# The first recurrence of a four-layer kernel: kept and added term of the state multiplied separately, next layer's products in TensorE's gaps

## The chip, the cores and the metric

The kernel runs on one core of a Trainium2 chip. The metric is the device time of one execution in microseconds; less is better. The time of the kernel before is the median of three runs.

## What is computed

Four layers follow one another on x of 8 sequences (B) of 256 tokens (T) with 256 channels (D), each with a residual: x = x + layer(x). The change touches the first; the second layer's products and vector work are woven into the first one's time loop.

```python
# layer 0, a gated recurrence over the 256 tokens; v* are terms of the condition vector
z = sigmoid(x_t @ W_z + h @ U_z + vz)
r = sigmoid(x_t @ W_r + h @ U_r + vr)
hh = tanh(x_t @ W + (r * h) @ U + vh)
h = (1 - z) * h + z * hh
# layer 1: forget, input and candidate products of all tokens, a normalisation, scans over time
# layer 2: a second recurrence;  layer 3: a mixture of four experts and a shared one
```

## The kernel before

**Data.** A state of 8 sequences by 256 channels stands as 128 partitions by 16 columns (K = 2 halves of 8). Every float32 matrix product is made of float16 parts: weights times 64 split in high and low (U0h, U0l), operands in high and low too, and three products high*high, low*high, high*low. For the 256x256 matrix of one gate this is 8 products with the high state (two blocks m, two halves k, two weight parts) and 4 with the low state, each with 8 columns (`gate_products`, the instruction at L316).

**Chunks.** The 256 steps run in 32 chunks of CH = 8 (`chunk0(t0, c)` on each engine; u is the step in the chunk). The x-part of the gates for a whole chunk stands in PSUM before the chunk begins: `project0` (6 products of 64 columns, at L294) for one gate and block, `condition0` (products of 128 columns with a scaled identity, at L361) for the condition terms. They are issued one chunk ahead. RZH are their banks, R, Z, H the 16 columns of one step. The recurrent products add to them.

**Layer 1 inside the loop.** In chunk c >= 1, `project1(n)`, 6 products of 64 columns at L294, gives one of layer 1's six blocks for the chunk before, at u = n + 1. ScalarE takes it in step n + 2 with `gate1`; the other element work of layer 1 lies on VectorE in `between(u, place, t0, c)`: place 0 is after z's use and ahead of the wait for tanh, place 1 after the new state. It also holds `split_low`, which splits later layers' weights, streamed in through `stage`.

**A step.** The order on each engine is written by hand, with one semaphore for each edge. TensorE: R with the high state (hs16), R with the low one (hl_), Z with both, `project0`, H with rh high, H with rh low, `condition0`, `project1`. ScalarE: sigmoid of R, sigmoid of Z, tanh of H, then other work. VectorE: rhh and rh32 (r*h in float16 and float32), rhl, then (1-z)*h into one slot of `fma_ab`, place 0, then two scans `fma` (L775), each over 32 elements, that compute z*hh + (1-z)*h as float16 and as float32, then the low part hl_ (L906), the addition of the state to X (L908) and place 1.

After the loop a tail finishes layer 1 for the last two chunks, with layer 2's recurrence and the experts behind it.

## Time and profile before

| | |
|---|---|
| time, median of 3 runs | 1219.52 us (1218.51 to 1219.69) |
| the profiled execution | 1219.43 us, span 1217.7 us |
| TensorE products (PE) | 1101.9 us, 90% of the span, 24190 instructions |
| VectorE (DVE) | 968.5 us, 80%, 5033 |
| ScalarE (ACT) | 621.2 us, 51%, 3092 |
| first recurrence | 14.3 to 572.7 us |

PE stands for TensorE's products, PEld for its weight loads; every product has one load. Products are pipelined and their recorded durations contain their latency, so busy shares of PE overstate how full it is; the distance from one start to the next tells its pace. The views used below are the waits (who waited for whom), the timeline (start, duration, engine, line, operation; consecutive instructions of one kind are one row with their count, in brackets the idle time before), the groups by line, and windows of time.

### The profile page before, as it was taken

The page shows a single profiled execution, that of the slowest core. Times are in us where ns is not written, and L with a number is a line of the kernel's source. Part 1 is how long each engine was busy: PE and PEld are TensorE (multiplying, and loading weights), DVE is VectorE, ACT ScalarE, POOL GpSimd, SP SyncE. Part 2 cuts the span into 40 slices and gives each one's busy share as a digit, 9 for nine tenths or more (in the row PEclk, how much of TensorE's full clock was granted, in tenths as well). Part 3 has the DMA queues.
Part 4 walks back from the last instruction along what each step waited for, and adds up shares of the span by engine and source line. Part 5 has one row for each costly group of instructions (what it writes and reads, how often), then busy time and mean ns, then how long its engine had stood idle before and what let it go on. Part 6 is the DMA issues. An engine that isn't in the chain of part 4 may idle for free.

```text
span 1217.7 us, 57652 instructions
## 1 busy us (share of the span) xinstructions
PE 1101.9 (90%) x24190; PEld 995.9 (82%) x24190; DVE 968.5 (80%) x5033; ACT 621.2 (51%) x3092; POOL 0.2 (0%) x4
## 2 busy tenths in 40 slices
PE   6888888898889888987479999999999999999997
PEld 6777777787778777876368899899889899999986
DVE  6688888888888888888878887877878777777778
ACT  3444444444444444444246666666666666666674
POOL 0000000000000000000000000000000000000000
PEclk9999999999999999999999999999999999999998
DMA  6010011001101110100000000000000000000002
GB/s 205 16 29 25 20 29 29 19 27 29 29 16 29 29 29 16 29 24 24 2 2 4 3 3 3 3 3 3 3 3 3 3 3 3 3 3 3 3 3 70
DMA packets 10452, 23.90 MB, mean 20 GB/s; under 512 B 1992, under 2 KB 4688, under 8 KB 10192
## 3 DMA queue, kind: packets, MB, share of 16 engines
q1 hardware_dynamic: 9760, 20.14, 5.7%
q8 instruction: 189, 3.10, 1.1%
q14 instruction: 71, 0.58, 0.2%
q10 hardware_dynamic: 432, 0.08, 0.0%
HBM read 18.12 MB, written 2.10 MB: 17 GB/s over the span
## 4 chain that ended last, share of the span: by engine, by line
PE 79%; DVE 12%; ACT 5%; issue 3%; DMA 0%; ACTq 0%; DVEq 0%
PE bank L316 27%; PE bank L479 15%; PE bank L488 14%; PE bank L294 9%; PE bank L449 6%; PE bank L443 6%; DVE hs L775 4%; ACT pre L621 4%; ACT gr L610 1%; DVE rh_hi L892 1%; DVE X L1197 1%; DVE X L967 1%; PE bank L361 1%; DVE fg_sum L1017 0%; DVE early L1054 0%
## 5 line engine op out<-in xcount | busy, mean ns | idle before, releaser
L479 PE MATMUL bank<-early,Sh 128*128 128x128 f16 x2272 | 233.8, 220 | 4.6 <-DVE early L997 4.6
L488 PE MATMUL bank<-Sh,early 128*128 128x256 f16 x1136 | 231.3, 273 | 5.0 <-DVE early L1054 4.9
L316 PE MATMUL bank<-hs,early 128*128 128x8 f16 x4080 | 186.5, 169 | 53.9 <-DVE hs L775 51.2
L316 PEld LDWEIGHTS bank<-hs,early 128*128 128x128 f16 x4080 | 148.7, 105 | 94.3 <-DVE hs L775 89.3
L479 PE MATMUL bank<-early,Sl 128*128 128x128 f16 x1136 | 204.7, 220 | 0.0
L479 PEld LDWEIGHTS bank<-early,Sh 128*128 128x128 f16 x2272 | 182.7, 98 | 6.7 <-DVE early L997 6.4
L687 ACT ACTIVATE early<-bank,eb1s 128x128 f32<-128x128 f32 x568 | 170.6, 356 | 10.3 <-PE bank L479 5.4
L443 PE MATMUL bank<-h_parts,Sl 128*128 128x8 f16 x3072 | 152.0, 167 | 19.8 <-DVE h_parts L1033 19.4
L443 PEld LDWEIGHTS bank<-h_parts,Sl 128*128 128x128 f16 x3072 | 119.0, 97 | 50.9 <-DVE h_parts L1033 38.0
L488 PE MATMUL bank<-Sl,early 128*128 128x256 f16 x568 | 155.3, 273 | 0.0
L659 ACT ACTIVATE stage<-fg_sum 128x32 f32<-128x32 f32 x256 | 59.3, 231 | 164.8 <-DVE fg_sum L1017 164.7
L316 PE MATMUL bank<-h_parts,early 128*128 128x8 f16 x2040 | 132.1, 170 | 0.0
L610 ACT ACTIVATE gr<-bank 128x16 f32<-128x16 f32 x256 | 46.8, 183 | 163.8 <-PE bank L316 162.5
L449 PE MATMUL bank<-h_parts,Sh 128*128 128x16 f16 x3072 | 129.7, 170 | 0.0
L488 PEld LDWEIGHTS bank<-Sh,early 128*128 128x128 f16 x1136 | 111.4, 98 | 15.9 <-DVE early L1054 5.8
L1054 DVE TENSOR_TENSOR early<-early 128x256 f16<-128x256 f32 (+1 forms) x256 | 114.2, 447 | 1.3 <-ACT early L700 1.2
L621 ACT ACTIVATE pre<-bank 128x16 f32<-128x16 f32 x256 | 47.4, 185 | 128.3 <-PE bank L316 128.3
L479 PEld LDWEIGHTS bank<-early,Sl 128*128 128x128 f16 x1136 | 111.6, 98 | 0.2
L449 PEld LDWEIGHTS bank<-h_parts,Sh 128*128 128x128 f16 x3072 | 107.6, 97 | 0.0
L316 PE MATMUL bank<-rh_hi,early 128*128 128x8 f16 x2040 | 95.9, 170 | 11.7 <-DVE rh_hi L892 11.7
L1017 DVE TENSOR_REDUCE fg_sum<-bank 128x32 f32<-128x64 f32 x256 | 57.5, 225 | 57.8 <-PE bank L449 43.0
L316 PEld LDWEIGHTS bank<-h_parts,early 128*128 128x128 f16 x2040 | 94.2, 106 | 8.8
(148 smaller groups left out, 2317.6 us busy)
## 6 DMA issues: line engine op xcount, KB each, us to landing
stage<-in_split SPq DMA_DIRECT2D x32, 384.0 KB, 3.2
out<-rows_last SPq DMA_DIRECT2D x16, 128.0 KB, 2.4
X<-in_xT SPq DMA_DIRECT2D x3, 512.0 KB, 11.7
pre<-in_c SPq DMA_DIRECT2D x1, 768.0 KB, 4.5
pre<-in_w SPq DMA_DIRECT2D x1, 768.0 KB, 6.6
pre<-in_u SPq DMA_DIRECT2D x1, 768.0 KB, 7.9
early<-in_eb SPq DMA_DIRECT2D x1, 640.0 KB, 3.9
X<-in_xT SPq DMA_DIRECT2D x1, 384.0 KB, 9.4
```

The source lines that it names most:

```text
L294: last = nc.tensor.matmul(out_, w[:, k, cols], parts[:, h, k, :].rearrange("p (t b) -> p t b", b=B), start=start and k == 0 and n == 0, st ...
L316: last = nc.tensor.matmul(psum[:, m, :], w[:, gate, k, m * P:(m + 1) * P], a[:, k * B:(k + 1) * B], start=False, stop=False, skip_group_ch ...
L443: nc.tensor.matmul(psum[:, (gate % 2) * K + m, 0, :], gate_at(Sl, WR[gate])[:, k, m * P:(m + 1) * P], hh_[:, k * B:(k + 1) * B], start=Fal ...
L449: last = nc.tensor.matmul(psum[:, (gate % 2) * K + m], gate_at(Sh, WR[gate])[:, k, m * P:(m + 1) * P], h_parts[:, :, k * B:(k + 1) * B], s ...
L479: last = nc.tensor.matmul(out_, w[:, m, cols], x[:, h, k, :], start=k == 0 and n == 0, stop=k == K - 1 and n == 2)
L488: last = nc.tensor.matmul(acc, part[:, t % 2, j, :], w[:, m, f * D:(f + 1) * D], start=f == 0 and n == 0, stop=False, skip_group_check=True)
L610: nc.scalar.activation(gr[:, :], R, ACT.Sigmoid, scale=UNSCALE).then_inc(r_sig, 1)
L621: nc.scalar.activation(fma_ab[:, :, 0], H, ACT.Tanh, scale=UNSCALE).then_inc(hh_tanh, 1)
L659: nc.scalar.activation(cell_add[:, :, 0::3], gates[:, 1, :, None].broadcast_to([P, K * B, 2]), ACT.Tanh, scale=UNSCALE / 4)
L687: last = nc.scalar.activation(G[:, t % 2, j, :], bank[t % 2][:, j * TC:(j + 1) * TC], ACT.Gelu_apprx_tanh, bias=eb1s[:, m * FC + f:m * FC ...
L1017: return nc.vector.tensor_reduce(gates[:, :, :], psum[c][:, u].rearrange("p g h b -> p g b h"), AX_X, ALU.add)
L1054: nc.vector.tensor_tensor(Gl[:, t % 2, 0:n, :], G[:, t % 2, 0:n, :], Gh[:, t % 2, 0:n, :], ALU.subtract)\
```

## The change

1. The state is not formed before it is multiplied. With h' = kept + added, kept = (1-z)*h and added = z*hh, VectorE makes float16 high and low parts of both; TensorE multiplies kept for R and Z of the next step (24 products of 8 columns) behind H, and added (24 products) where the state's stood. The float32 state is made by one addition. Scans, `fma_m`, `fma_ab` and `hs16` are gone.
2. `project1(n)` is cut in two: its first three products stand between the high and low H products of step n + 1, the others between the high and low R products of step n + 2.
3. `condition0` is cut in two, at u = 0 and u = 7, in the place where the other steps have `project0`.
4. The state is added to X one step later (`add_state`), and the pieces of `between` are moved between places; `normal` is cut in two halves, and part of what the last chunk left to do is done behind the loop.

```diff
@@ -354,9 +358,9 @@
                                             start=k == 0, stop=k == K - 1)
             last.then_inc(v_psum, 1)
-            def condition0(c, g, start=True):
-                for h in range(2):
+            def condition0(c, g, halves=range(2), start=True):
+                for h in halves:
                     v = v0_parts[:, h:h + 1, g * K * B:(g + 1) * K * B]
                     last = nc.tensor.matmul(bank[2 * g + c % 2][:, 0:CC * K].rearrange("p (t n) -> p t n", t=CH), I64[:, :],
                                             v.broadcast_to([P, CH, K * B]), start=start and h == 0, stop=False,
...
@@ -378,32 +382,45 @@
                 for u in range(CH):
                     t = t0 + u
                     R, Z, H = (RZH[c % 2][g][:, u] for g in range(3))
-                    h16 = hs16[:, :, 1]
                     begun = c == 0 and u == 0
                     if c == 0 and u == 1:
                         pe.wait_ge(u0_ready, 3)
                     if not begun:
-                        pe.wait_ge(h_hi_ready, t + 1)
-                        gate_products(R, U0h, U0l, h16, 0, "hi")
-                        pe.wait_ge(h_lo_ready, t + 1)
+                        pe.wait_ge(added_hi_ready, t)
+                        gate_products(R, U0h, U0l, hh_, 0, "hi")
+                        if c >= 1 and 2 <= u <= 3 * K + 1:
+                            project1(u - 2, products=PRODUCTS[3:])
+                        pe.wait_ge(added_lo_ready, t)
                         gate_products(R, U0h, U0l, hl_, 0, "lo").then_inc(r_psum, 1)
-                        gate_products(Z, U0h, U0l, h16, 1, "hi")
+                        gate_products(Z, U0h, U0l, hh_, 1, "hi")
                         gate_products(Z, U0h, U0l, hl_, 1, "lo").then_inc(z_psum, 1)
-                    ahead = c < T // CH - 1
-                    if ahead and 1 <= u <= 3 * K:
-                        project0(c + 1, (u - 1) // K, (u - 1) % K)
+                    if c < T // CH - 1:
+                        if u == 0:
+                            for g in range(3):
+                                condition0(c + 1, g, halves=(0,))
+                        elif u <= 3 * K:
+                            project0(c + 1, (u - 1) // K, (u - 1) % K)
+                        else:
+                            for g in range(3):
+                                condition0(c + 1, g, halves=(1,))
                     if not begun:
                         pe.wait_ge(rh_hi_ready, t + 1)
                         gate_products(H, U0h, U0l, rhh, 2, "hi")
+                        if c >= 1 and 1 <= u <= 3 * K:
+                            if c == 1 and u == 1:
+                                pe.wait_ge(stage_free, W1_PIECES)
+                            project1(u - 1, products=PRODUCTS[:3])
                         pe.wait_ge(rh_lo_ready, t + 1)
                         gate_products(H, U0h, U0l, rhl, 2, "lo").then_inc(hh_psum, 1)
-                    if ahead and u < 2:
-                        for g in ((0, 1), (2,))[u]:
-                            condition0(c + 1, g)
-                    if c >= 1 and 1 <= u <= 3 * K:
-                        if c == 1 and u == 1:
-                            pe.wait_ge(stage_free, W1_PIECES)
-                        project1(u - 1)
+                    if not begun and t + 1 < T:
+                        R, Z = (RZH[(c + (u + 1) // CH) % 2][g][:, (u + 1) % CH] for g in range(2))
+                        pe.wait_ge(kept_hi_ready, t + 1)
+                        gate_products(R, U0h, U0l, kept_hi, 0, "hi")
+                        gate_products(Z, U0h, U0l, kept_hi, 1, "hi")
+                        pe.wait_ge(kept_lo_ready, t + 1)
+                        gate_products(R, U0h, U0l, kept_lo, 0, "lo")
+                        gate_products(Z, U0h, U0l, kept_lo, 1, "lo")
             pe.wait_ge(x0_ready, 1)
             for g in range(3):
...
@@ -609,7 +626,7 @@
                     act.wait_ge(r_psum, t + 1)
                     nc.scalar.activation(gr[:, :], R, ACT.Sigmoid, scale=UNSCALE).then_inc(r_sig, 1)
                     act.wait_ge(z_psum, t + 1)
-                    nc.scalar.activation(fma_m[:, :, 1], Z, ACT.Sigmoid, scale=UNSCALE).then_inc(z_sig, 1)
+                    nc.scalar.activation(gz[:, :], Z, ACT.Sigmoid, scale=UNSCALE).then_inc(z_sig, 1)
                     if u == 0 and c >= 1:
                         act.wait_ge(x1_added, t0)
                         x1_high(t0 - CH)
...
@@ -618,7 +635,7 @@
                             act.wait_ge(in_x[0], 16)
                         x0_high(t0 + 2 * CH, c)
                     act.wait_ge(hh_psum, t + 1)
-                    nc.scalar.activation(fma_ab[:, :, 0], H, ACT.Tanh, scale=UNSCALE).then_inc(hh_tanh, 1)
+                    nc.scalar.activation(h_new, H, ACT.Tanh, scale=UNSCALE).then_inc(hh_tanh, 1)
                     if c >= 1 and u >= 2:
                         if c == 1 and u == 2:
                             act.wait_ge(in_late, IN_LATE)
...
@@ -771,11 +785,6 @@
             dve.wait_ge(in_u0, 16)
             low_parts(U0l, U0h, stage_u0, u0_hi, u0_ready)
-            def fma(out_):
-                return nc.vector.tensor_tensor_scan(out_, flat3(fma_m), flat3(fma_ab), 0.0,
-                                                    ALU.mult, ALU.add)
             def x1_lo(t):
                 return nc.vector.tensor_tensor(x1_parts[:, 1], X[:, :, bass.ds(t * B, CC)], x1_parts[:, 0], ALU.subtract)
...
@@ -785,8 +794,9 @@
             def gate_inverse(k):
                 return nc.vector.reciprocal(sum_c[:, k, :], sum_c[:, k, :])
-            def normal():
-                return nc.vector.tensor_tensor(norm_fi, fi_c, sum_c[:, None, :, :].broadcast_to([P, 2, K, CC]), ALU.mult)
+            def normal(ks=slice(0, K)):
+                return nc.vector.tensor_tensor(norm_fi[:, :, ks], fi_c[:, :, ks],
+                                               sum_c[:, None, ks, :].broadcast_to([P, 2, len(range(K)[ks]), CC]), ALU.mult)
             by_b = lambda ap: ap.rearrange("p k (t b) -> p k b t", b=B)
...
@@ -834,80 +844,83 @@
                 nc.vector.scalar_tensor_tensor(lo, stage[:, unit, j % 3 * PIECE:(j % 3 + 1) * PIECE], piece_scale(n), hi,
                                                ALU.mult, ALU.subtract).then_inc(stage_free, 1)
+            def add_state(t, h):
+                xs = X[:, :, bass.ds(t * B, B)]
+                return nc.vector.tensor_tensor(xs, xs, halves(h), ALU.add).then_inc(x1_added, 1)
             def between(u, place, t0, c):
                 x1, gates, tail, ahead = c >= 1, c >= 1, c >= 2, c < T // CH - 2
                 if place == 0:
+                    if u == 0 and x1:
+                        dve.wait_ge(x1_hi_ready, t0)
+                        x1_lo(t0 - CH)
                     if u == 1 and tail:
-                        normal()
+                        normal(slice(1, K))
                     if u == 2 and tail:
                         new_info()
+                    if u == 3 and ahead:
+                        dve.wait_ge(x0_hi_ready, t0 + CH)
+                        x0_lo(t0 + 2 * CH, c)
+                    if u == 4 and tail:
+                        add_decay(t0 - 2 * CH)
+                    if u == 5 and gates:
+                        gate_sum(0)
+                    if u == 5 and tail:
+                        chunk_product((t0 - CH) // CH)
+                    if u == 6 and gates:
+                        normal(slice(0, 1))
+                    if u == 7 and tail:
+                        kept_to_end(t0 - 2 * CH)
+                else:
+                    if u == 0 and tail:
+                        gate_inverse(1)
+                    if u == 1 and c >= 3:
+                        decay_carry()
+                    if u == 2 and tail:
+                        kept_carry()
                     if u == 3 and tail:
                         decay_scan()
                     if u == 4 and tail:
                         suffix_scan()
-                    if u == 5 and tail:
-                        kept_scan()
-                    if u == 6 and gates:
-                        gate_sum(1)
-                    if u == 6 and tail:
-                        decay_carry()
-                else:
-                    if u == 0 and x1:
-                        dve.wait_ge(x1_hi_ready, t0)
-                        x1_lo(t0 - CH)
-                    if u == 2 and ahead:
-                        dve.wait_ge(x0_hi_ready, t0 + CH)
-                        x0_lo(t0 + 2 * CH, c)
-                    if u == 2 and tail:
-                        kept_carry()
-                    if u == 3 and tail:
-                        add_decay(t0 - 2 * CH)
-                    if u == 4 and gates:
-                        gate_sum(0)
-                    if u == 4 and tail:
-                        chunk_product((t0 - CH) // CH)
                     if u == 5 and gates:
                         gate_inverse(0)
-                    if u == 6 and gates:
-                        gate_inverse(1)
-                    if u == 7 and tail:
-                        kept_to_end(t0 - 2 * CH)
+                    if u == 6 and tail:
+                        kept_scan()
+                    if u == 7 and gates:
+                        gate_sum(1)
                 for j, n in enumerate(chunk_pieces(t0, c)):
                     if LO_PLACES(c)[j] == (u, place):
                         split_low(n, t0, c, j)
-                if c >= 2:
-                    for j, n in enumerate(chunk_pieces(t0 - CH, c - 1)):
-                        if LO_PLACES(c - 1)[j] == (u + CH, place):
-                            split_low(n, t0 - CH, c - 1, j)
             def chunk0(t0, c):
                 for u in range(CH):
                     t = t0 + u
-                    h, new = hs32[:, u % 2, :, 1], hs32[:, (u + 1) % 2]
+                    h, new = hs32[:, u % 2], hs32[:, (u + 1) % 2]
+                    dve.wait_ge(h_32_ready, t + 1)
                     dve.wait_ge(r_sig, t + 1)
                     nc.vector.tensor_tensor(rhh[:, :], gr[:, :], h, ALU.mult).then_inc(rh_hi_ready, 1)
                     nc.vector.tensor_tensor(rh32, gr[:, :], h, ALU.mult).then_inc(rh_32_ready, 1)
+                    if t:
+                        add_state(t - 1, h)
                     dve.wait_ge(rh_32_ready, t + 1)
                     nc.vector.tensor_tensor(rhl[:, :], rh32, rhh[:, :], ALU.subtract).then_inc(rh_lo_ready, 1)
                     dve.wait_ge(z_sig, t + 1)
-                    nc.vector.scalar_tensor_tensor(fma_ab[:, :, 1], fma_m[:, :, 1], 1.0, h, ALU.subtract, ALU.mult,
-                                                   reverse0=True).then_inc(zh_ready, 1)
+                    for dst, signal in ((kept_hi, kept_hi_ready), (h_kept, kept_32_ready)):
+                        nc.vector.scalar_tensor_tensor(dst, gz[:, :], 1.0, h, ALU.subtract, ALU.mult, reverse0=True)\
+                            .then_inc(signal, 1)
+                    dve.wait_ge(kept_32_ready, t + 1)
+                    nc.vector.tensor_tensor(kept_lo, h_kept, kept_hi, ALU.subtract).then_inc(kept_lo_ready, 1)
                     between(u, 0, t0, c)
                     dve.wait_ge(hh_tanh, t + 1)
-                    dve.wait_ge(zh_ready, t + 1)
-                    fma(flat3(hs16[:, :, :])).then_inc(h_hi_ready, 1)
-                    fma(flat3(new)).then_inc(h_32_ready, 1)
-                    dve.wait_ge(h_32_ready, t + 2)
-                    nc.vector.tensor_tensor(hl_, new[:, :, 1], hs16[:, :, 1], ALU.subtract).then_inc(h_lo_ready, 1)
-                    xs = X[:, :, bass.ds(t * B, B)]
-                    nc.vector.tensor_tensor(xs, xs, halves(new[:, :, 1]), ALU.add).then_inc(x1_added, 1)
-                    if u == CH - 1:
-                        dve.wait_ge(x1_added, t + 1)
+                    nc.vector.tensor_tensor(hh_, gz[:, :], h_new, ALU.mult).then_inc(added_hi_ready, 1)
+                    nc.vector.tensor_tensor(h_added, gz[:, :], h_new, ALU.mult).then_inc(added_32_ready, 1)
+                    dve.wait_ge(added_32_ready, t + 1)
+                    nc.vector.tensor_tensor(hl_, h_added, hh_, ALU.subtract).then_inc(added_lo_ready, 1)
+                    nc.vector.tensor_tensor(new, h_added, h_kept, ALU.add).then_inc(h_32_ready, 1)
                     between(u, 1, t0, c)
             for c in range(2):
@@ -925,6 +938,11 @@
                 decay_scan()
                 then_wait(kept_scan())
+            dve.wait_ge(h_32_ready, T + 1)
+            add_state(T - 1, hs32[:, T % 2])
+            decay_carry()
+            dve.wait_ge(x1_added, T)
+            then_wait(gate_inverse(1))
             normal().then_inc(last_norm, 1)
             dve.wait_ge(last_norm, 1)
             dve.wait_ge(last_gates, 1)
```

Left out of it: buffers and semaphores of the new terms (`kept_parts` float16, `h_new`, `h_kept`, `h_added` float32), `project` and `project1` with a list of products to issue (`PRODUCTS` is the six of them in order), and `split_low`'s places, now place 1 of steps 1, 2 and 7.

## Rows read from the trace of the kernel before

**Rows 1.** The waits from 60 to 560 us: total, times, longest.

```profile
ACT gr L610 <- PE bank L316: 143.8, 228, 0.7
```

**Rows 2.** The scans of L775: durations in ns, first and last start in us.

```profile
L775 DVE TENSOR_TENSOR_SCAN pre<-pre x256: 199/201/203, 14.5 to 572.7; 128x32 f32<-128x32 f32 x128
```

**Rows 3.** Timeline of the weight loads, step u = 3: start, duration in us.

```profile
404.37 0.29 PEld L316 LDWEIGHTS bank<-hs,early 128*128 128x128 f16 x8 [0.35 <-DVE hs L775]
404.70 0.18 PEld L316 LDWEIGHTS bank<-h_parts,early 128*128 128x128 f16 x4
404.81 0.29 PEld L316 LDWEIGHTS bank<-hs,early 128*128 128x128 f16 x8
...
405.13 0.34 PEld L294 LDWEIGHTS bank<-x_parts,early 128*128 128x128 f16 x6
405.46 0.29 PEld L316 LDWEIGHTS bank<-rh_hi,early 128*128 128x128 f16 x8
405.76 0.19 PEld L316 LDWEIGHTS bank<-rh_lo,early 128*128 128x128 f16 x4
405.86 0.34 PEld L294 LDWEIGHTS bank<-pre,early 128*128 128x128 f16 x6
```

**Rows 4.** Timeline of ScalarE, the same step.

```profile
405.01 0.18 ACT L610 ACTIVATE gr<-bank 128x16 f32<-128x16 f32 x1 [0.33 <-PE bank L316]
405.33 0.19 ACT L612 ACTIVATE pre<-bank 128x16 f32<-128x16 f32 x1
406.07 0.18 ACT L621 ACTIVATE pre<-bank 128x16 f32<-128x16 f32 x1 [0.55 <-PE bank L316]
```

**Rows 5.** Timeline of VectorE, the same step.

```profile
404.10 0.22 DVE L775 TENSOR_TENSOR_SCAN hs<-pre 128x32 f16<-128x32 f32 x1 [0.20 <-ACT pre L621]
404.24 0.20 DVE L775 TENSOR_TENSOR_SCAN pre<-pre 128x32 f32<-128x32 f32 x1
404.47 0.18 DVE L906 TENSOR_TENSOR h_parts<-pre,hs 128x16 f16<-128x16 f32 x1
...
405.23 0.18 DVE L892 TENSOR_TENSOR rh_hi<-gr,pre 128x16 f16<-128x16 f32 x1 [0.19 <-ACT gr L610]
...
405.53 0.17 DVE L895 TENSOR_TENSOR rh_lo<-pre,rh_hi 128x16 f16<-128x16 f32 x1
405.62 0.17 DVE L898 SCALAR_TENSOR_TENSOR pre<-pre 128x16 f32<-128x16 f32 x1
```

**Rows 6.** Timeline of the weight loads behind the first recurrence.

```profile
574.68 1.94 PEld L294 LDWEIGHTS bank<-pre,early 128*128 128x128 f16 x36 [2.44 <-DVE pre L780]
```

**Rows 7.** Windows: bounds, length, PE busy and count, clock, DMA share, GB/s.

```profile
100.00:560.00 460.00, 408.35 (x9602) 1.00 0.09 25
640.00:1190.00 550.00, 544.58 (x11435) 1.00 0.01 4
```

**Rows 8.** Groups by line, 100 to 560 and 640 to 1190 us: busy us, mean ns.

```profile
L294 PE MATMUL bank<-pre,early 128*128 128x64 f16 x942 | 76.8, 238 | 0.0
L294 PE MATMUL bank<-x_parts,early 128*128 128x64 f16 x936 | 75.1, 237 | 0.0
...
L294 PE MATMUL bank<-x_parts,Sh 128*128 128x64 f16 x672 | 56.3, 192 | 0.0
```

**Rows 9.** Timeline of TensorE's products in the second recurrence.

```profile
1001.02 0.19 PE L294 MATMUL bank<-x_parts,Sh 128*128 128x64 f16 x1
...
1001.19 0.22 PE L479 MATMUL bank<-early,Sh 128*128 128x128 f16 x1
```

**Rows 10.** Groups by line from 60 to 560 us: count, busy us, mean ns.

```profile
L786 DVE RECIPROCAL pre<-pre 128x64 f32<-128x64 f32 x58 | 31.6, 545 | 0.0
...
L827 DVE TENSOR_TENSOR X<-X,pre 128x128 f32<-128x128 f32 x28 | 10.9, 388 | 0.0
```

**Rows 11.** Timeline of VectorE at the end of the recurrence.

```profile
572.58 0.23 DVE L775 TENSOR_TENSOR_SCAN hs<-pre 128x32 f16<-128x32 f32 x1 [0.16 <-ACT pre L621]
...
573.47 0.42 DVE L789 TENSOR_TENSOR pre<-pre 128x256 f32<-128x256 f32 x1
```

More of the change, by code:

```diff
@@ L148, in build @@
         gr, gz = sb("gr", [P, K * B]), sb("gz", [P, K * B])
-        fma_m, fma_ab = (temp(2 * K * B).rearrange("p (j s) -> p j s", s=2) for _ in range(2))
+        h_new, h_kept, h_added = (temp(K * B) for _ in range(3))
         cell_mul, cell_add, cells = (stage[:, 0, n * 4 * K * B:(n + 1) * 4 * K * B].rearrange("p (j s) -> p j s", s=4)
@@ L156, in build @@
         fg_sum, o_sum = sb("fg_sum", [P, 2 * K, B]), sb("o_sum", [P, K, B])
-        hs32, hs16 = temp(4 * K * B).rearrange("p (i j s) -> p i j s", i=2, s=2), sb("hs16", [P, K * B, 2], F16)
+        hs32, kept_parts = temp(2 * K * B).rearrange("p (i j) -> p i j", i=2), sb("kept_parts", [P, 2, K * B], F16)
+        kept_hi, kept_lo = kept_parts[:, 0, :], kept_parts[:, 1, :]
         h32 = stage[:, 1, 0:CH * K * B].rearrange("p (k n) -> p k n", k=K)
@@ L194, in build @@
         rh_hi_ready, rh_32_ready, rh_lo_ready = sem("rh_hi_ready"), sem("rh_32_ready"), sem("rh_lo_ready")
-        h_hi_ready, h_32_ready, h_lo_ready = sem("h_hi_ready"), sem("h_32_ready"), sem("h_lo_ready")
-        zh_ready, x1_added = sem("zh_ready"), sem("x1_added")
+        added_hi_ready, added_32_ready, added_lo_ready = sem("added_hi_ready"), sem("added_32_ready"), sem("added_lo_ready")
+        kept_hi_ready, kept_32_ready, kept_lo_ready = sem("kept_hi_ready"), sem("kept_32_ready"), sem("kept_lo_ready")
+        h_32_ready, x1_added = sem("h_32_ready"), sem("x1_added")
         last_info, x0_hi_ready, x1_hi_ready = sem("last_info"), sem("x0_hi_ready"), sem("x1_hi_ready")
@@ L244, in build @@
         HI_STEPS = lambda c: (0, 1, 2, 3, 4, 5) if c == 0 else (0, 1, 5)
-        LO_PLACES = lambda c: tuple((u, 0) for u in range(1, 7)) if c == 0 else ((1, 1), (7, 0), (CH, 0))
+        LO_PLACES = lambda c: tuple((u, 1) for u in (range(1, 7) if c == 0 else (1, 2, 7)))
         @block.sync
@@ L286, in routed_rows, with project @@
             return flat3(rows_last[:, bass.ds(t0, TS), :])
-        def project(out_, wh, wl, m, parts, start):
+        PRODUCTS = [(k, n) for k in range(K) for n in range(3)]
+        def project(out_, wh, wl, m, parts, start, products=PRODUCTS):
             cols = slice(m * P, (m + 1) * P)
-            for k in range(K):
-                for n, (w, h) in enumerate(((wh, 0), (wl, 0), (wh, 1))):
-                    last = nc.tensor.matmul(out_, w[:, k, cols], parts[:, h, k, :].rearrange("p (t b) -> p t b", b=B),
-                                            start=start and k == 0 and n == 0, stop=False, skip_group_check=True)
+            for k, n in products:
+                w, h = ((wh, 0), (wl, 0), (wh, 1))[n]
+                last = nc.tensor.matmul(out_, w[:, k, cols], parts[:, h, k, :].rearrange("p (t b) -> p t b", b=B),
+                                        start=start and k == 0 and n == 0, stop=False, skip_group_check=True)
             return last
@@ L368, in project0, with project1 @@
                 project(RZH[c % 2][g][:, :, m, :], W0h[:, g], W0l[:, g], m, x_parts[:, c % 2], start=start)
-            def project1(n, psum=P1 * K * 2):
+            def project1(n, psum=P1 * K * 2, products=PRODUCTS):
                 g, m = L1_ORDER[n]
-                return project(psum[n], W1h[:, g], W1l[:, g], m, x1_parts, start=True)
+                return project(psum[n], W1h[:, g], W1l[:, g], m, x1_parts, start=True, products=products)
             def chunk0(t0, c):
@@ L726, in _ @@
             nc.vector.memset(eps[:, :], EPS)
-            nc.vector.memset(fma_m, 0.0)
             for t in (decay_m, decay_a, info, kept, one_first, chunk_f, chunk_one):
@@ L735, in _ @@
             nc.vector.memset(hs32, 0.0).then_inc(h_32_ready, 1)
-            nc.vector.memset(hs16[:, :, :], 0.0).then_inc(h_hi_ready, 1)
-            nc.vector.memset(hl_, 0.0).then_inc(h_lo_ready, 1)
             def x0_hi(t, c):
```

## The prediction

> **What bounds the kernel now.** I read the list of waits first, then one step of the recurrence engine by engine in the timeline, then the costs of single instruction groups, and last the pace of TensorE's products in two stages. In the list of waits the reader is to see that ScalarE's sigmoid waits for TensorE's products in most steps [rows 1]: the stage is a chain that runs round the engines. The state update's scan ran 256 times from 14.3 to 572.7 us [rows 2], so a step takes (572.7 - 14.5) / 255 = 2.189 us, and this stage is 558 us of the span of 1217.7.
>
> Step u = 3 of one chunk shows the chain; each start below is read from [rows 3 to 5]. Scan at 404.10, first R product with the high state 0.27 later (404.37), first R product with the low state 0.33 later (404.70), sigmoid of r 0.31 later (405.01), rh_hi on VectorE 0.22 later (405.23), first H product 0.23 later (405.46), low H products 0.30 later (405.76), tanh 0.31 later (406.07), the next scan another 0.22 later (taken as from gr to rh_hi). The sum is 2.19, the measured step, so every other thing in the step lies beside this chain. Whatever keeps R's or H's last products, the two activations or the two VectorE products waiting costs its full length; all else costs nothing until its cover is used up.
>
> **TensorE's paces.** Twelve Z products with 8 columns take from 404.81 to 405.13: 0.0267 us each [rows 3]. Products with 64 columns take 0.053 each: 36 weight loads in 1.94 us, of which the last is 0.10 to 0.13, are (1.94 - 0.1) / 35 [rows 6]. With these the step before holds 36 x 0.0267 + 12 x 0.053 = 1.60 us of TensorE's slots in 2.19.
>
> The pace of 0.053 is the lower of TensorE's two clock levels, 1.2 GHz, though the clock column prints 1.00 for both stages [rows 7]. The rows that tell it: the same instruction (L294, 64 columns) takes 237 or 238 ns between 100 and 560 us and 192 ns after 640 us [rows 8], and there six 64-column products and then the next one of another kind start from 1001.02 to 1001.19, 0.028 each [rows 9]. The column's 1.00 for the first stage is therefore not what I count with. The Trainium skill's page TensorE: Matmul & The Clock Gate, section Part 1, says that the throttled level is the default and that activity releases it, and warns that trace events of this clock can be unreliable; the durations here agree.
>
> **The change, part by part.**
>
> *State split into kept and added.* The scan over 32 elements becomes a plain product over 16. Its own start to the first R product is then like rh_hi to the first H product, 0.23 instead of 0.27. The second half, made from product, 32-bit product and subtraction, is the pattern rh_hi to low H products: 405.76 - 405.23 = 0.53 [rows 3, 5], against 404.70 - 404.10 = 0.60 now. That saves 0.07 us per step on the chain. Over 255 steps it alone is 18 us.
>
> *Kept products.* Each step gets 24 more products with 8 columns (16 high, 8 low): 24 x 0.0267 = 0.64. They stand after the four low H products. From the first low H product to the next step's first R product the chain needs 0.31 + 0.22 + 0.23 = 0.76; TensorE has 28 x 0.0267 = 0.75 to do. They are covered, by 0.01. The cover is the wait for tanh and the added product; if it is gone each 0.01 costs 2.5 us in all. Before, 64-column products of the next layer lay in this place (405.86, 0.34 us [rows 3]); this is why they are moved.
>
> *Next layer's products into the gaps.* In steps 1 to 6 of a chunk three of them stand between the high and low H products, and in steps 2 to 7 three between the high and low R products. The distance from first high to first low product is 0.30 by the chain; the eight high ones take 8 x 0.0267 = 0.21. The room is 0.087, the three products take 3 x 0.053 = 0.16. So each insertion delays the chain by 0.073. A lower bound: loads run ahead of products (the six loads at 405.86 last 0.34 with the last one's 0.10 included, so they were issued at 0.048 and the first ones faster), and if one 8-column slot is won back by this, the delay is 0.05. An upper bound is the full 0.16 less nothing but rounding in the room, 0.08. I take 0.073, because the 36-run with its 0.053 is the same instruction.
>
> The five steps 2 to 6 get two insertions: -0.07 + 0.146 = +0.076 each. Steps 1 and 7 get one: +0.003 each. Step 0 gets none: -0.07. A chunk is 5 x 0.076 + 2 x 0.003 - 0.07 = +0.316. TensorE alone gives a floor for the five: 60 x 0.0267 + 12 x 0.053 = 2.24, against 2.19 now, so even with free insertions they would not get shorter. 2.24 lies 0.03 below the chain's 2.266.
>
> *Condition products.* They move from behind H to the place of project0 in steps 0 and 7. Three products with 128 columns are taken as six with 64, 0.32, where 0.76 - 16 x 0.0267 = 0.33 is free. Nothing.
>
> *VectorE.* Three more instructions in a step. By the pattern of rh_hi, the kept terms start at +0.39, +0.48 and +0.69 after rh_hi (0.30 for a waited subtraction, 0.09 for one behind another [rows 5]), the spare piece at +0.78. The added product is due at 0.23 + 0.30 + 0.31 + 0.22 = +1.06, or +1.13 with an insertion. The longest piece there, add_decay, records 0.39 [rows 10]; starts follow about 0.08 before the recorded end [rows 5], so it is out at +1.09 in step 4, where 1.13 is due. The pieces behind the new state start at +0.48 of 1.06, and the reciprocal of 0.55 [rows 10] ends at 1.03. All are hidden, with 0.03 to spare. In step 0 ScalarE's high part of x1 now waits for the addition that follows rh_hi; it has the time until tanh. If a piece is late, rh_hi or the added product, and all behind them, move with it.
>
> *The ends.* Chunk 0 has no next layer: seven steps at -0.07 are -0.5. After the last step normal() started 0.89 after the last scan (572.58 to 573.47 [rows 11]). Now the state's sum, the addition to X, a reciprocal of 0.55 and the waits lie ahead: about 0.4 + 0.2 + 0.2 + 0.7 = 1.5. That is +0.6, on the path since the next layer's low part follows it. Bounds +0.3 and +0.8.
>
> **Sum.** 31 x 0.316 = 9.8, -0.5, +0.6: +9.9 us. The profiled execution took 1219.43 (its span 1217.7 and 1.7 around it), the median is 1219.52. I forecast 1229.4, that is 0.8% slower.
>
> **Rivals.**
>
> *The clock rises (25%), the one on the other side.* TensorE's slots fill 1.60 / 2.19 = 73% now and would fill 2.24 / 2.27, nearly all, in five of eight steps. If that lifts it to 2.4 GHz in the recurrence, three 64-column products take 3 x 0.028 = 0.085, inside the room of 0.087: the insertions are free, and 255 x -0.07 + 0.6 = -17 gives 1202; the last of four products ending some 0.005 earlier twice a step gives 1 or 2 us more: 1200 or 1201. For it: the later stage stays at the upper level with TensorE 99% busy (544.58 of 550 us [rows 7]). Against it: the 36 products that follow each other from 574.68 on keep the lower pace to their end [rows 6], and the added products are short ones: a full step moves 60 x 8 + 12 x 64 = 1248 columns where it moved 1056. It decides as soon as the level stays up in more than a third of the stage. The Trainium skill's page on TensorE (same part) lets steady work raise the clock, which would be this case; its section Back-to-back issue gap gives all products of up to 64 columns one gap of about 25 ns, by which three would fit the room and the time would be about 1202. [...]
>
> *The insertions cost less at the lower clock (12%).* With 0.05 each, the five steps are +0.03 by the chain but TensorE's floor holds them at +0.05; with -0.02 twice and -0.07 a chunk is +0.14, in all +4.4: 1224. With 0.03 more won, it ends near no change.
>
> *A queue is late (8%).* TensorE has 0.01 of room behind H and two waits more per step; VectorE has 0.03. If either lacks 0.03 to 0.05 in most steps, 248 x 0.03 to 0.05 is 7 to 12 us on top: 1237 to 1242.
>
> **How the numbers follow.** Forecast 55% at 1229, with its own range of 1223 to 1236 from the bounds of the insertion and the ends. The range of 8 in 10 takes in the clock case: 1199 to 1236. A measurement of this kernel can tell about 0.2%, 2.4 us: faster 27% (the clock case and a little of a mixture), within it 4%, slower 69%.
>
> **What would show it.** Right: steps 2 to 6 at 2.26 to 2.27 us, step 0 at 2.12, a start-to-start from first high to first low product of 0.37 in steps with an insertion, L294 still at 237 ns before 570 us, TensorE's idle time before its products nearly gone. The waits of TensorE for the state's scan should vanish and the added product follow tanh by 0.22. Wrong by the clock: L294 at 192 ns in the recurrence and all steps near 2.1. Wrong by a queue: kept products still running when the added product is ready, or rh_hi starting more than 0.22 after the sigmoid.

## The result and the profile after

The changed kernel takes 1249.3 us, the kernel before 1219.6: 1.0245 times as long, with an interval of 1.0232 to 1.0258. The profiled execution took 1249.95, its span is 1248.2. The direction was forecast, the size was not: 1229.4 was said, with a range of 1199 to 1236.

The same step u = 3 as in [rows 3 to 5], now one chunk later. TensorE's weight loads:

```profile
405.95 0.29 PEld L320 LDWEIGHTS bank<-h_parts,early 128*128 128x128 f16 x8
406.16 0.18 PEld L298 LDWEIGHTS bank<-pre,early 128*128 128x128 f16 x3
406.27 0.56 PEld L320 LDWEIGHTS bank<-h_parts,early 128*128 128x128 f16 x16
406.75 0.34 PEld L298 LDWEIGHTS bank<-x_parts,early 128*128 128x128 f16 x6
407.15 0.29 PEld L320 LDWEIGHTS bank<-rh_hi,early 128*128 128x128 f16 x8
407.36 0.18 PEld L298 LDWEIGHTS bank<-pre,early 128*128 128x128 f16 x3
407.47 0.24 PEld L320 LDWEIGHTS bank<-rh_lo,early 128*128 128x128 f16 x4
407.63 0.72 PEld L320 LDWEIGHTS bank<-kept_parts,early 128*128 128x128 f16 x24
408.28 0.29 PEld L320 LDWEIGHTS bank<-h_parts,early 128*128 128x128 f16 x8
```

ScalarE (L627 sigmoid of R, L629 of Z, L638 tanh):

```profile
406.63 0.18 ACT L627 ACTIVATE gr<-bank 128x16 f32<-128x16 f32 x1 [0.33 <-PE bank L320]
406.95 0.18 ACT L629 ACTIVATE gz<-bank 128x16 f32<-128x16 f32 x1
407.83 0.19 ACT L638 ACTIVATE pre<-bank 128x16 f32<-128x16 f32 x1 [0.70 <-PE bank L320]
...
408.97 0.18 ACT L627 ACTIVATE gr<-bank 128x16 f32<-128x16 f32 x1 [0.75 <-PE bank L320]
```

VectorE (L919 the added product, L922 its low part, L904 rh_hi, L909 rh_lo):

```profile
405.72 0.18 DVE L919 TENSOR_TENSOR h_parts<-gz,pre 128x16 f16<-128x16 f32 x1
...
406.01 0.18 DVE L922 TENSOR_TENSOR h_parts<-pre,h_parts 128x16 f16<-128x16 f32 x1
...
406.92 0.17 DVE L904 TENSOR_TENSOR rh_hi<-gr,pre 128x16 f16<-128x16 f32 x1 [0.21 <-ACT gr L627]
...
407.21 0.17 DVE L909 TENSOR_TENSOR rh_lo<-pre,rh_hi 128x16 f16<-128x16 f32 x1
...
408.05 0.18 DVE L919 TENSOR_TENSOR h_parts<-gz,pre 128x16 f16<-128x16 f32 x1
```

Follow the chain round: added product 405.72, first R product 405.95 (0.23), sigmoid 406.63 (0.68, where it was 0.64), rh_hi 406.92, first H product 407.15 (0.23), tanh 407.83 (0.68, where it was 0.61), next added product 408.05 (0.22). That is 2.33 us. One link was not in the forecast: from the sigmoid's start to rh_hi it is 0.29 here, 0.28 in the neighbours, where it was 0.22 [rows 4, 5]. It is there in every step, also in the short ones. From sigmoid to sigmoid the steps with both insertions take 2.33 us, six intervals in a chunk, the two others 2.17; a chunk is 18.33 us against 17.51.

The sign that was forecast for an insertion, 0.37 from the first high to the first low H product, is there. The loads above show 0.32, as they run ahead of their products; the products themselves start 0.37 apart here, and 0.36 to 0.37 in 181 of 255 steps:

```profile
407.15 0.38 PE L320 MATMUL bank<-rh_hi,early 128*128 128x8 f16 x8
...
407.52 0.28 PE L320 MATMUL bank<-rh_lo,early 128*128 128x8 f16 x4
```

The clock stayed where it was, and TensorE's products now fill the recurrence. First the L298 products' shortest, median and longest duration in ns, from 100 to 560 us, then the window (bounds, length, PE busy and count, clock, DMA share, GB/s); against [rows 7, 8] the duration is the same and the idle time is gone:

```profile
L298 PE MATMUL bank<-pre,early x900: 214/239/243, 100.6 to 559.2; 128*128 128x64 f16 x180
```

```profile
100.00:560.00 460.00, 459.44 (x13969) 1.00 0.10 26
```

Where the 30.5 us of span came from: the start lies 1.6 later (first sigmoid at 15.04 instead of 13.44, behind an input's landing; over the traces of all versions it lies between 13.4 and 16.4, so this is not put down to the change), 31 chunks at +0.83 are 25.7, nine late steps of 2.35 to 2.68 instead of their 2.33 or 2.17 some 1.8. The tail is next: against [rows 11], normal() starts 1.40 after the last added product, where it was 0.89 after the scan, +0.5. About 1 us is spread over what follows.

```profile
601.57 0.17 DVE L919 TENSOR_TENSOR h_parts<-gz,pre 128x16 f16<-128x16 f32 x1
...
602.97 0.42 DVE L798 TENSOR_TENSOR pre<-pre 128x256 f32<-128x256 f32 x1
```

### The profile page after: what moved, and what is told of

Its sections match the earlier page's. It is cut to its first block, busy times and chain, and to the rows that moved or that the text cites. A ratio compares the mean times of both kernels' runs of the same rounds, so it can differ in the third digit from the quotient of the medians.

```text
span 1248.2 us, 70638 instructions
## 1 busy us (share of the span) xinstructions
PE 1192.0 (95%) x30286; PEld 1120.8 (90%) x30286; DVE 1021.4 (82%) x5829; ACT 624.0 (50%) x3092; POOL 0.2 (0%) x4
## 4 chain that ended last, share of the span: by engine, by line
PE 90%; DVE 7%; ACT 1%; issue 1%; DMA 0%; ACTq 0%; DVEq 0%
PE bank L320 34%; PE bank L496 15%; PE bank L505 14%; PE bank L298 13%; PE bank L466 6%; PE bank L460 6%; PE bank L365 2%; DVE X L1215 1%; DVE X L985 1%; DVE fg_sum L1035 0%; DMA pre<-in_ident 0%; DVE early L1072 0%; DVE pre L980 0%; PE bank L356 0%; DVE stage L1045 0%
## 5 line engine op out<-in xcount | busy, mean ns | idle before, releaser
L320 PE MATMUL bank<-h_parts,early 128*128 128x8 f16 x6120 | 237.5, 169 | 0.7 <-DVE h_parts L919 0.7
L320 PEld LDWEIGHTS bank<-h_parts,early 128*128 128x128 f16 x6120 | 213.1, 106 | 1.3 <-issue 0.9
L320 PE MATMUL bank<-kept_parts,early 128*128 128x8 f16 x6096 | 198.4, 168 | 0.0
L320 PEld LDWEIGHTS bank<-kept_parts,early 128*128 128x128 f16 x6096 | 182.2, 104 | 0.0
L627 ACT ACTIVATE gr<-bank 128x16 f32<-128x16 f32 x256 | 46.8, 183 | 160.0 <-PE bank L320 157.0
L298 PE MATMUL bank<-pre,early 128*128 128x64 f16 x1152 | 121.6, 232 | 2.9 <-DVE pre L789 2.9
L638 ACT ACTIVATE pre<-bank 128x16 f32<-128x16 f32 x256 | 47.6, 186 | 151.4 <-PE bank L320 148.9
```

Source lines behind the costliest of these rows:

```text
L298: last = nc.tensor.matmul(out_, w[:, k, cols], parts[:, h, k, :].rearrange("p (t b) -> p t b", b=B), start=start and k == 0 and n == 0, st ...
L320: last = nc.tensor.matmul(psum[:, m, :], w[:, gate, k, m * P:(m + 1) * P], a[:, k * B:(k + 1) * B], start=False, stop=False, skip_group_ch ...
L627: nc.scalar.activation(gr[:, :], R, ACT.Sigmoid, scale=UNSCALE).then_inc(r_sig, 1)
L638: nc.scalar.activation(h_new, H, ACT.Tanh, scale=UNSCALE).then_inc(hh_tanh, 1)
```

## The experiments

### The wait ahead of rh_hi: e1, e2, e8

The change had put a wait for the float32 state ahead of the wait for the sigmoid. e1 exchanges the two in the changed kernel:

```diff
-                    dve.wait_ge(h_32_ready, t + 1)
                     dve.wait_ge(r_sig, t + 1)
+                    dve.wait_ge(h_32_ready, t + 1)
```

> The changed kernel with only the two waits ahead of rh_hi exchanged: first the wait for r's sigmoid (the late one), then the wait for the float32 state (long there). Theory 1 (the late signal was the second of two waits, and that costs rh_hi 0.06 us in each step): rh_hi starts 0.22 after the sigmoid again instead of 0.28, steps become 2.27 and 2.11 us, and the time falls by 255 x 0.06 = 15 us to 1234. Rival (rh_hi is late because VectorE's queue holds three more instructions a step, or because TensorE is full): it stays at 0.28 and the time at 1249.

Measured: 1230.7 us, 1.0080 (1.0065 to 1.0095) of before on the same chip (1220.7). VectorE and ScalarE of e1:

```profile
408.13 0.17 DVE L904 TENSOR_TENSOR rh_hi<-gr,pre 128x16 f16<-128x16 f32 x1
...
409.25 0.17 DVE L919 TENSOR_TENSOR h_parts<-gz,pre 128x16 f16<-128x16 f32 x1
```

```profile
407.91 0.18 ACT L627 ACTIVATE gr<-bank 128x16 f32<-128x16 f32 x1 [0.56 <-PE bank L320]
...
409.04 0.19 ACT L638 ACTIVATE pre<-bank 128x16 f32<-128x16 f32 x1 [0.42 <-PE bank L320]
...
410.16 0.18 ACT L627 ACTIVATE gr<-bank 128x16 f32<-128x16 f32 x1 [0.64 <-PE bank L320]
```

rh_hi is 0.22 behind the sigmoid again. Steps are 2.255 and 2.10 us, where they were 2.33 and 2.17. The order of two waits, nothing else, was 18.6 us by the two medians, 20 by their ratios to before (1.0245 and 1.0080; the two were not measured together). In the steps it is 0.07, or 0.075, over 255 of them, a little more than the 0.06 that I read from the rounded starts.

e2 and e8 each put the same wait into the kernel before, e2 ahead of the sigmoid's and e8 behind it (one of the two added lines each):

```diff
+                    dve.wait_ge(h_32_ready, t + 1)   # e2
                     dve.wait_ge(r_sig, t + 1)
+                    dve.wait_ge(h_32_ready, t + 1)   # e8
```

> The kernel before with one wait added: ahead of rh_hi and of the wait for r's sigmoid it waits for the float32 state of the step before, which is long there; nothing else is changed. Theory 1: rh_hi starts 0.28 instead of 0.22 after the sigmoid and the time rises by 255 x 0.06 = 15 us to 1235. Rival: a satisfied wait costs nothing, 1219.5; then the added instructions of the changed kernel are what makes its rh_hi late.

> The kernel before with the same wait added as in e2, but behind the wait for r's sigmoid instead of ahead of it. Theory 1 (it is the order that costs, not the number of waits): rh_hi starts 0.22 after the sigmoid as before and the time is 1219.5 to 1222. Rival (any second wait costs 0.06 to 0.07 a step): 1238 as e2.

Measured: e2 1239.2 us, 1.0153 (1.0136 to 1.0170); e8 1218.8 us, 1.0000 (0.9991 to 1.0009). A sigmoid and its rh_hi, in e2 (405.13 to 405.42) and in e8 (404.80 to 405.02), one fence for each engine:

```profile
405.13 0.18 ACT L610 ACTIVATE gr<-bank 128x16 f32<-128x16 f32 x1 [0.74 <-PE bank L316]
```

```profile
405.42 0.18 DVE L893 TENSOR_TENSOR rh_hi<-gr,pre 128x16 f16<-128x16 f32 x1 [0.34 <-ACT gr L610]
```

```profile
404.80 0.18 ACT L610 ACTIVATE gr<-bank 128x16 f32<-128x16 f32 x1 [0.33 <-PE bank L316]
```

```profile
405.02 0.18 DVE L893 TENSOR_TENSOR rh_hi<-gr,pre 128x16 f16<-128x16 f32 x1 [0.19 <-ACT gr L610]
```

So the rival falls: it is not the number of instructions in VectorE's queue, as the kernel before has none of the added ones and shows the same 0.29; nor the number of waits, as e8 has two as well. It is the order: when a wait that has long been met is written ahead of the one that comes late, the instruction starts 0.07 us later. It is shown for this one instruction and this pair of waits; what in it takes the time is not. e2 rose by 18.5, not 15: steps went from 2.188 to 2.257, and six steps of 2.56 to 2.61 us give 2 us more.

### The insertions and the split: e3, e6

e3 leaves the next layer's products out of the loop from chunk 2 on (layer 1 then works on the sums of chunk 1); e6 does the same to e1:

```diff
-                        if c >= 1 and 2 <= u <= 3 * K + 1:
+                        if c == 1 and 2 <= u <= 3 * K + 1:
                             project1(u - 2, products=PRODUCTS[3:])
...
-                        if c >= 1 and 1 <= u <= 3 * K:
+                        if c == 1 and 1 <= u <= 3 * K:
```

> The changed kernel without the next layer's products inside the loop from chunk 2 on (left out, so layer 1 works on the sums of chunk 1). Theory 2 (each three products with 64 columns in a gap cost the chain 0.08 us at TensorE's lower clock, and nothing else of TensorE's work is on the chain): the full steps fall from 2.33 to 2.17 like those of chunk 0, 30 x 6 x 0.16 = 29 us, to 1220. Rival (the full steps are bound by TensorE's 24 kept products behind H, which run until the added product is ready): most of the gain stays away, over 1235.

> The changed kernel with the waits of rh_hi exchanged and the next layer's products left out of the loop from chunk 2 on (layer 1 then works on the sums of chunk 1). It measures the state's split alone. Theory: every step is 2.10 to 2.11 us against 2.19 before, so 1230.7 - 30 x 6 x 0.15 = 1203 to 1205. Rival (the split itself gains little, the gaps cost little): above 1212.

Measured: e3 1222.8 us, 1.0017 (1.0008 to 1.0027); e6 1202.6 us, 0.9865 (0.9852 to 0.9878) of before on its chip (1219.4). From one sigmoid to the next in e6:

```profile
405.24 0.18 ACT L627 ACTIVATE gr<-bank 128x16 f32<-128x16 f32 x1 [0.67 <-PE bank L320]
...
407.34 0.18 ACT L627 ACTIVATE gr<-bank 128x16 f32<-128x16 f32 x1 [0.57 <-PE bank L320]
```

e3's steps are 2.18 throughout, e6's 2.107 on the mean of a chunk. e6 is the split by itself, but for chunk 1, which keeps its insertions: -0.081 a step, -16.8 us with the tail. Between e6 and e1 lie the insertions: (1.0080 - 0.9865) x 1219.6 = 26 us, and a chunk of 17.73 against 16.85, which is 0.88 for twelve, 0.073 for one. e3's fall of 26.5 us from 1249.3 is short of the expected 29: its steps came out at 2.18 and not 2.17, and it has eleven late ones where the changed kernel has nine.

### The kept products: e4, e7

e4 takes the 24 kept products and their waits away, so the gates see the added term alone:

```diff
-                        pe.wait_ge(kept_hi_ready, t + 1)
-                        gate_products(R, U0h, U0l, kept_hi, 0, "hi")
...
-                        gate_products(Z, U0h, U0l, kept_lo, 1, "lo")
```

> The changed kernel without the 24 products with the kept term and their two waits (left out, so the gates see the added term alone). Theory 2: they are covered by tanh and the added product, so the time stays within 3 us of 1249 and the full steps at 2.33. Rival (they bind, TensorE is full): the full steps fall to the chain of 2.27 or below, 1233 or less.

Measured: 1249.5 us, 1.0236 (1.0220 to 1.0251). Its weight loads behind the low H products and its sigmoids:

```profile
404.05 0.24 PEld L320 LDWEIGHTS bank<-rh_lo,early 128*128 128x128 f16 x4
404.86 0.29 PEld L320 LDWEIGHTS bank<-h_parts,early 128*128 128x128 f16 x8 [0.57 <-DVE h_parts L914]
```

```profile
405.54 0.18 ACT L622 ACTIVATE gr<-bank 128x16 f32<-128x16 f32 x1 [0.33 <-PE bank L320]
...
407.88 0.18 ACT L622 ACTIVATE gr<-bank 128x16 f32<-128x16 f32 x1 [0.74 <-PE bank L320]
```

TensorE waits 0.57 us for the added product where the kept ones stood, and the step is still 2.34 (2.33 on the median, as in the changed kernel). They cost nothing that these runs can tell, as the intervals of the two ratios overlap. A TensorE that shows 459 of 460 us busy was not what bound this stage.

e7 puts the next layer's six products in one piece behind the kept ones, on top of e1, and takes them out of both gaps:

```diff
-                        if c >= 1 and 2 <= u <= 3 * K + 1:
-                            project1(u - 2, products=PRODUCTS[3:])
...
-                            project1(u - 1, products=PRODUCTS[:3])
...
                         gate_products(Z, U0h, U0l, kept_lo, 1, "lo")
+                    if c >= 1 and 1 <= u <= 3 * K:
...
+                        project1(u - 1)
```

> The changed kernel with the waits of rh_hi exchanged and the next layer's six products in one piece behind the kept products, as far back as they can stand, not in the gaps. Theory (behind H TensorE has 0.75 us of products for 0.76 us of chain, so six more of 0.053 delay the next state's first product by 0.31): the full steps go from 2.257 to 2.10 + 0.31 = 2.41, the time to 1230.7 + 31 x 6 x 0.16 = 1260. Rival (there is free time there, the insertions were the costly place): below 1230.

Measured: 1242.1 us, 1.0189 (1.0175 to 1.0203), worse than e1, but by 13 us (by the ratios) and not 29. The added product on VectorE, TensorE's products behind it, and the next sigmoid:

```profile
406.52 0.16 DVE L917 TENSOR_TENSOR h_parts<-gz,pre 128x16 f16<-128x16 f32 x1
```

```profile
406.11 0.78 PE L320 MATMUL bank<-kept_parts,early 128*128 128x8 f16 x24
406.75 0.48 PE L298 MATMUL bank<-pre,early 128*128 128x64 f16 x6
407.04 0.81 PE L320 MATMUL bank<-h_parts,early 128*128 128x8 f16 x24
```

```profile
407.56 0.18 ACT L625 ACTIVATE gr<-bank 128x16 f32<-128x16 f32 x1 [0.89 <-PE bank L320]
```

The first R product starts 0.52 to 0.54 after the added product, where e1 and e6 have 0.24: the six make it 0.29 late, near the 0.31 that was expected. But from it to the sigmoid it is 0.52 and not 0.59 as in e6: the eight high R products need less time than the low part of the added term takes to come, so TensorE waits between high and low R, and by the forecast's sum this room is 0.087 with nothing in it. A late start uses up the room instead of adding to the step, and 0.07 of the delay is taken back there. So the step is 2.33, not 2.41. The expectation left this room out. An insertion in a gap has used up that room already, and what goes beyond it costs in full.

### A version that beats both: e5, e9

By these numbers the split is worth 17 us and its place behind H is full. e5 makes room: the low part of the kept term is not multiplied by itself, a scan adds it to the added term. TensorE has 8 products less a step. On top of e1:

```diff
-                        pe.wait_ge(kept_lo_ready, t + 1)
-                        gate_products(R, U0h, U0l, kept_lo, 0, "lo")
-                        gate_products(Z, U0h, U0l, kept_lo, 1, "lo")
...
+                    nc.vector.tensor_tensor(hh_, z, tanh, ALU.mult).then_inc(added_hi_ready, 1)
+                    dve.wait_ge(kept_lo_ready, t + 1)
+                    nc.vector.tensor_tensor_scan(flat3(h_added), flat3(fma_m), flat3(fma_ab), 0.0,
+                                                 ALU.mult, ALU.add).then_inc(added_32_ready, 1)
...
+                        if c >= 1 and 1 <= u <= 3 * K:      # behind the low H products
+                            project1(u - 1, products=PRODUCTS[1:5])
```

The first product stands in H's gap, the sixth in the next R's.

> A version meant to beat both: the changed kernel with the waits of rh_hi in the other order, and with the kept term's low part not multiplied by itself: a scan adds it to the added term (as z*tanh + low part) before that one's low part is taken. TensorE issues 8 products of 8 columns fewer a step (0.21 us), and the freed place behind H takes four of the next layer's six products; one stands in each gap, where the chain leaves 0.087 us for 0.053. Theory: no insertion costs anything, the scan makes the low R products 0.03 later, all steps are about 2.13 us against 2.19 before, so the time is 1219.5 - 14 + 2 (tail and late instruction fetches) = 1207 to 1210. Rival (an insertion costs its whole length, not its length less the gap): 6 x 2 x 0.05 more a chunk, 1226 or more.

Measured: 1212.8 us, 0.9949 (0.9936 to 0.9963) of before (1219.4), so 0.5% faster than before and 2.9% than the changed kernel. Weight loads of one step of e5, then its added product, the first R product and ScalarE:

```profile
405.36 0.29 PEld L321 LDWEIGHTS bank<-rh_hi,early 128*128 128x128 f16 x8
405.57 0.10 PEld L299 LDWEIGHTS bank<-pre,early 128*128 128x128 f16 x1
405.66 0.18 PEld L321 LDWEIGHTS bank<-rh_lo,early 128*128 128x128 f16 x4
405.76 0.24 PEld L299 LDWEIGHTS bank<-pre,early 128*128 128x128 f16 x4
405.92 0.56 PEld L321 LDWEIGHTS bank<-kept_parts,early 128*128 128x128 f16 x16
406.41 0.29 PEld L321 LDWEIGHTS bank<-h_parts,early 128*128 128x128 f16 x8
```

```profile
406.18 0.17 DVE L921 TENSOR_TENSOR h_parts<-pre 128x16 f16<-128x16 f32 x1
```

```profile
406.43 0.36 PE L321 MATMUL bank<-h_parts,early 128*128 128x8 f16 x8
```

```profile
404.92 0.18 ACT L627 ACTIVATE gr<-bank 128x16 f32<-128x16 f32 x1 [0.72 <-PE bank L321]
...
407.06 0.18 ACT L627 ACTIVATE gr<-bank 128x16 f32<-128x16 f32 x1 [0.41 <-PE bank L321]
```

From first high to first low H product it is 0.30 with one product between, as it was with none [rows 3]: this insertion is free. All steps are 2.15, with and without next layer's products; 2.13 was expected, and 0.02 x 255 = 5 us are about what the gain, 6.2 us, is short of the forecast. After the first chunks no step of e5 is late by more than 0.07.

e9 puts all six behind H and none in a gap (the two other `project1` lines of e5 are gone):

```diff
-                            project1(u - 1, products=PRODUCTS[1:5])
+                            project1(u - 1, products=PRODUCTS)
```

> The version e5 with all six of the next layer's products behind H, ahead of the kept ones, and none in the gaps. TensorE then has 0.11 + 0.27 to 0.32 + 0.43 = 0.81 to 0.86 us behind the first low H product, where the chain leaves about 0.78. Theory (one product in each gap is free, a sixth and fifth behind H are not): steps 1 to 6 get 0.03 to 0.08 longer, 6 to 15 us over e5, 1219 to 1228. Rival (six fit, since loads run ahead of products): 1213 or less.

Measured: 1214.8 us, 0.9962 (0.9948 to 0.9976). The steps are the same 2.15 as e5's. The added product, the R products and the sigmoid of e9:

```profile
406.92 0.17 DVE L918 TENSOR_TENSOR h_parts<-pre 128x16 f16<-128x16 f32 x1
```

```profile
407.27 0.81 PE L321 MATMUL bank<-h_parts,early 128*128 128x8 f16 x24
```

```profile
407.81 0.18 ACT L624 ACTIVATE gr<-bank 128x16 f32<-128x16 f32 x1 [0.41 <-PE bank L321]
```

The rival was right about the steps, not about the reason, and its 1213 was not reached. The six do not fit behind H: the first R product starts 0.35 after the added product, where e5 above has 0.25 and e9's own steps without the six have 0.23. From there to the sigmoid it is 0.54, where e5 has 0.63 and those steps 0.65, so the 0.12 is taken back between high and low R. This room is wider than e7's, as the scan makes the low part later. The two versions' intervals overlap, and I take no difference from them.

## Why the prediction was wrong

- **The step that failed** is in the chain itself: the link from the sigmoid to rh_hi ("rh_hi on VectorE 0.22 later") was carried over unchanged, though the change puts a second wait ahead of rh_hi. I priced the two waits more on TensorE and the three instructions more on VectorE, and put this wait at nothing without a reason. It measured +0.07 a step, 18.6 us in all (e1; e2 gives 18.5 in the other kernel), and that alone takes the time beyond the range.
- **The rest of the sum, +9.9,** meets the 10.0 us by which e1 stands over before. That it does so to 0.1 is luck. Between the two profiled executions it is 11.6: in e1's the recurrence is 8.1 us longer where 9.3 was forecast, it starts 2.1 later, and what follows takes 1.4 more where 0.6 was forecast. The split gave 3 us more than forecast, and some 1.5 us of late steps were in no term.
- **Split, -0.07 a step: right, slightly small.** e6 shows -0.081 a step. With the tail 16.8 us were gained, against 255 x 0.07 - 0.6 = 17.3; about 0.9 us of insertions in chunk 1 are still in e6's time.
- **Insertions, +0.073 each: right.** e6 and e1 give 0.073, and the products' starts the forecast 0.37. The lower bound, that loads running ahead win back a slot, does not hold: the loads show 0.32, the products do not.
- **Kept products covered by 0.01: right**, as far as e4 can tell. What the prediction did not say is that behind this cover lies another, the room between high and low R, which took back 0.07 of e7's delay and all 0.12 of e9's.
- **TensorE's floor of 2.24 us** was not reached by any version with the same products. The full steps of e1 are at 2.255, only 0.015 above; that the chain holds them there is argued from e6's 2.107 and two gaps of 0.37 instead of 0.30 between products, which make 2.25; no run took TensorE's work out of e1.
- **Condition products and VectorE's pieces: nothing, right.** In e1 rh_hi starts 0.22 after the sigmoid and the added product 0.22 after tanh in every step of a chunk, with the reciprocal and the longest pieces in place.
- **Tail +0.6:** 0.5 measured up to normal(). **The rise of the clock** did not come: L298 stays at 239 ns with TensorE at 459.4 of 460 us.
- **"A queue is late", 8%,** named the symptom (rh_hi more than 0.22 behind the sigmoid), but with another cause and 7 to 12 us. The range ended at 1236, below even this rival's 1237 to 1242.

Open: the late steps (nine in the changed kernel, six in e1, six in e2, none in e7 after the first chunks, up to 0.4 us each). Some 2 us hang on them. In the one at 468.71 of the changed kernel rh_hi starts 0.63 after the sigmoid with both operands there. In the changed kernel they come 44 and 9 steps apart by turns, in e2 31. Among the transfers in these traces are packets of 8 KB on queue 14, of the kind that the profile calls "instruction", some 15 us apart in the changed kernel; in it and in e2 one of them starts 1.3 to 2.8 us after every late step. In e1 they do not go together, and no run was made on the cause.

## What to carry to other kernels

On a chain of short steps, count the waits of each instruction on it, and try the order in which the one that comes late is written first and those long met behind it. A gap on the chain takes only what is shorter than the gap (here 0.087 us, one 64-column product). Work put ahead of such a gap may be late by as much as the gap is wide, so sum it up to the end of the gap and not to its start. A load's start is not its product's: read what a chain waits for from the products. A busy share near 100% does not show the bound: take the work away and see whether the step moves.

## What the runs showed of the hardware

- **The order of two waits on VectorE.** A wait already met, written first, delays the start by 0.07 us after the late signal (0.29 instead of 0.22); written second it costs nothing (1.0000 with an interval of 0.0009 to both sides). The Trainium skill's page VectorE: DVE Perf Modes, section The DRAIN you can't avoid, says of eight VectorE copies in a row that a semaphore after each costs nothing extra. The added wait here is for VectorE's own semaphore too, but beside one for ScalarE: e8 agrees with the page for it in second place, and in first place e2 measures 0.07 us.
- **The clock column.** The two levels were read from durations ahead of the result, against a column that said 1.00. In e8, whose steps are those of the kernel before, the record is there from the start. Windows of e8:

```profile
20.00:560.00 540.00, 477.73 (x11260) 0.50 0.09 25
660.00:1200.00 540.00, 533.80 (x11126) 1.00 0.02 5
```

0.50 is 1.2 GHz, for the recurrence from 20 us on. The kernel before has the same 238 ns for its 64-column products [rows 8] and the same step, so where the column says 1.00 for this stage I take the record of it as missing. TensorE without idle time did not raise the level here: in e5, whose record is there too, it was busy for 455.95 of 460 us at 0.50.

```profile
100.00:560.00 460.00, 455.95 (x13167) 0.50 0.10 26
```
